# Gelu written back into the PSUM bank of its product, in an attention and mixture-of-experts layer

## The chip, the cores and the metric

The kernel runs on one core of one Trainium2 chip. The metric is the device time of one launch in microseconds, the median of several runs.

## The reference

One layer works on x of shape 4 x 512 x 128 (four batches of 512 tokens, 128 features), all in fp32:

```python
h = _layernorm(x) * (1 + ca) + sa
x = x + ga * attention(h)                   # one head, softmax(q k^T / sqrt(128)) v
h = _layernorm(x) * (1 + cb) + sb
sh = gelu(h @ sw1 + sb1);  shared_out = sh @ sw2 + sb2
h1 = gelu(einsum('td,edh->teh', h, rw1) + rb1)          # E = 8 experts, hidden size 256
expert_out = einsum('teh,ehd->ted', h1, rw2) + rb2
mixed = einsum('ted,te->td', expert_out, weights)       # the two largest router probabilities
x = x + gb * (shared_out + mixed)
```

The scales and shifts (sa, ca, ga, sb, cb, gb) come from a small modulation product per batch. Every token goes through all eight experts, and the router's weight, zero for six of them, is multiplied in.

## The kernel before, in words

The features lie on the 128 partitions and a batch's 512 tokens along the free dimension. fp32 products are made of three matmuls at the fast fp32r rate: each operand is split into a coarse part (hi) and a fine part (lo), and `product` (line 927) adds hi x hi, hi x lo and lo x hi in one PSUM bank. A matmul of such a product has 512 columns.

The first stage is attention, over four batches in half-batches. The last stage is the experts: 4 batches x 9 experts (the shared one first) x 2 halves of the hidden size are 72 steps, K = 0 to 71, with `b, k = divmod(K, 18)`. `k < HC` (HC = 2) is the shared expert. A step K goes through these functions:

- TensorE, `hidden(K)` (line 1079): the product of w1 and the normalised tokens h2, into one of four banks, `hid_ps[K % AHEAD]`, AHEAD = 4 (banks 0 to 3).
- ScalarE, `gelus(K)` (line 538): gelu with its bias, from that bank into a ring of SL = 4 tiles in SBUF, `act_sb` (the memory of the attention's `p_sb`).
- VectorE, `weigh(K)` (line 853), not for the shared expert: the tile times the router's weight of this expert (`wb`, spread over the partitions by a DMA), into `t_sb`, a second ring of four in SBUF (`pt_sb` in the profile).
- ScalarE, `split_hi(K)` (line 549): the coarse part `t_hi`, from `t_sb`, or for the shared expert from `act_sb`.
- VectorE, `split_lo(K)` (line 867): the fine part `t_lo`.
- TensorE, `accumulate(K)` (line 1096): the product of w2 and t, added up over the 18 steps of a batch in one bank.

Each engine takes its instructions in the order in which they are written and waits at semaphores; nothing else orders the work. For step K of the loop TensorE's order is hidden(K+4), then transposes or router products of a later batch where they fall due, then accumulate(K). ScalarE's is gelus(K+1), `h2_make` of a later batch where due, split_hi(K). VectorE's is weigh(K+1), one or two small steps of the next batch's routing, split_lo(K).

Around the seam between the stages the order is written out by hand. Before the loop stand hidden(0) to hidden(3) between the last projections and context products of attention. In step K = 1 TensorE also makes the transposes of batch 2's normalised tokens (`n2_transposes`, line 997; `H2_LATE = ((B - 2, 1), ...)`), and ScalarE its `h2_make` (line 486) in its step K = 3, ahead of split_hi(3). VectorE, before its loop, makes `weights_t(0)`, split_lo(0), and the last half-batch's residual and statistics; weigh(2) and split_lo(1) come in step K = 1.

A bank of `hid_ps` is free for hidden(K+4) when gelu(K) has run: `pe.wait_ge(gelu_ready, K - AHEAD + 1)` (line 1092). The ring slot of a gelu is free when step K - 4 was multiplied, or for the shared expert split (lines 541 to 546).

Of the kernel before, what the change touches and what calls it, by code (L numbers as in the profile page):

```python
# [7 lines left out]
ALU = mybir.AluOpType  # L8
ACT = mybir.ActivationFunctionType
# [6 lines left out]
def adaln_attention_moe(nc, x, early, late, router_b, w1, w2, rb2, out):  # L16
# [21 lines left out]
    HC = w1.shape[2] // P  # L38
    NK = NE * HC
# [11 lines left out]
    AHEAD = 4  # L51
# [6 lines left out]
    with ExitStack() as ctx:  # L58
        def sb(name, shape, dt=F32):
            return ctx.enter_context(nc.sbuf_tensor(name, shape, dt))  # L60

        def sem(name):
            return ctx.enter_context(nc.semaphore(name))

        def full(t):

            return t.bitcast(F32)
# [11 lines left out]
        b1 = late_sb[:, o:o + NK].rearrange("p (e c) -> p e c", c=HC); o += NK  # L79
# [58 lines left out]
        p_sb = sb("p_sb", [P, T, S])  # L138
# [15 lines left out]
        wb = (wb_even, w_sb[:, 0:E * S].rearrange("p (e s) -> p e s", e=E))  # L154
# [4 lines left out]
        h2_lo = sb("h2_lo", [P, B, S], F32R)  # L159
        SL = 4  # L160

        act_sb = p_sb
        t_sb = pt_sb[:].rearrange("p a k q -> p (a k q)").rearrange("p (a s) -> p a s", a=SL)
        t_hi = sb("t_hi", [P, SL, S], F32R)
        t_lo = sb("t_lo", [P, SL, S], F32R)
# [6 lines left out]
        hid_ps = bank[0:AHEAD]  # L172
# [93 lines left out]
        gelu_ready = sem("gelu_ready")  # L266
        wt_stored = sem("wt_stored")
        wb_in = {e: sem(f"wb_in{e}") for e in range(1, NE)}
        weighed_ready = sem("weighed_ready")
        t_hi_ready = sem("t_hi_ready")  # L270
        t_lo_ready = sem("t_lo_ready")
# [15 lines left out]
        def weighed(K):  # L287

            b, k = divmod(K, NK)
            return b * (NK - HC) + max(0, k + 1 - HC)  # L290
# [146 lines left out]
        def _(act):  # L437
# [73 lines left out]
            for u in range(U + 1):  # L511
                b, first = u // HB, u % HB == 0
# [25 lines left out]
            def gelus(K):  # L538
                b, k = divmod(K, NK)
                act.wait_ge(hidden_ready, K + 1)  # L540
                if K >= SL:
                    if (K - SL) % NK < HC:
                        act.wait_ge(t_hi_ready, K - SL + 1)
                        act.wait_ge(t_lo_ready, K - SL + 1)
                    else:
                        act.wait_ge(weighed_ready, weighed(K - SL))
                act.activation(act_sb[:, K % SL], hid_ps[K % AHEAD][:], ACT.Gelu, bias=b1[:, k // HC, k % HC:k % HC + 1]).then_inc(gelu_ready, 1)  # L547

            def split_hi(K):
                k = K % NK  # L550
                if k < HC:
                    act.wait_ge(gelu_ready, K + 1)
                else:
                    act.wait_ge(weighed_ready, weighed(K))
                if K >= SL:
                    act.wait_ge(accumulated, K - SL + 1)
                    act.wait_ge(t_lo_ready, K - SL + 1)
                src = act_sb if k < HC else t_sb
                act.activation(t_hi[:, K % SL], src[:, K % SL], ACT.Copy).then_inc(t_hi_ready, 1)  # L559

            def weight_rows(b):
                act.wait_ge(wst_transposed, b + 1)
# [12 lines left out]
            weight_rows(0)  # L575
            router_exp(1)
            gelus(0)
            gelus(1)
            c_evict(U - 1)
            for K in range(B * NK):  # L580
                b, k = divmod(K, NK)
                if 2 <= K + 1 < B * NK:
                    gelus(K + 1)
                for late, when in H2_LATE:
                    if K == when + 2:
                        h2_make(late)
                split_hi(K)
                if b + 1 < B and k == WT_AT[b > 0] + 2:
                    weight_rows(b + 1)
                if b and k == 2:  # L590
                    y_evac(b - 1)
# [5 lines left out]
        def _(dve):  # L597
# [216 lines left out]
            for u in range(U + 1):  # L814
                b, first = u // HB, u % HB == 0
# [37 lines left out]
            def weigh(K):  # L853
                b, k = divmod(K, NK)
                if k < HC:
                    return
                e = k // HC
                dve.wait_ge(gelu_ready, K + 1)
                dve.wait_ge(wb_in[e], 16 * (b + 1))
                if K >= SL:  # L860
                    dve.wait_ge(t_hi_ready, K - SL + 1)
                    dve.wait_ge(t_lo_ready, K - SL + 1)
                elif K == HC:
                    dve.wait_ge(context_ready, U)
                dve.tensor_tensor(t_sb[:, K % SL], act_sb[:, K % SL], wb[b % 2][:, e - 1], ALU.mult).then_inc(weighed_ready, 1)  # L865

            def split_lo(K):
                k = K % NK
                dve.wait_ge(t_hi_ready, K + 1)
                if K >= SL:  # L870
                    dve.wait_ge(accumulated, K - SL + 1)
                src = act_sb if k < HC else t_sb
                dve.tensor_tensor(t_lo[:, K % SL], src[:, K % SL], full(t_hi[:, K % SL]), ALU.subtract).then_inc(t_lo_ready, 1)  # L873

            def output(b):
                dve.wait_ge(y_transposed, b + 1)
# [13 lines left out]

            weights_t(0)
            split_lo(0)
            residual(U - 1)
            stats2(U - 1)
            for K in range(B * NK):
                b, k = divmod(K, NK)
                if K + 1 < B * NK:
                    weigh(K + 1)
                if b + 1 < B:
                    if b and k == ROUTE_AT:  # L900
                        route = router_steps(b + 1)
                    if b == 0 or k >= ROUTE_AT:
                        next(route, None)
                if K:
                    split_lo(K)
                for late, when in LOGITS_LATE:
                    if K == when + 1:
                        router_logits(late)
                if b + 1 < B:
                    if b and k >= ROUTE_AT:  # L910
                        next(route, None)
                    if k == WT_AT[b > 0] + 3:
                        weights_t(b + 1)
                if NORM2_LAST <= K < NORM2_LAST + T:
                    norm2(B - 1, K - NORM2_LAST)
                for late, when in H2_LO_LATE:
                    if K == when:
                        h2_split_lo(late)
                if b and k == 6:
                    output(b - 1)  # L920
# [5 lines left out]
        def _(pe):  # L926
            def product(ps, lhs, rhs, start=True, stop=True):

                pe.matmul(ps, lhs[0], rhs[0], start=start, stop=False)  # L929
                pe.matmul(ps, lhs[0], rhs[1], start=False, stop=False)  # L930
                return pe.matmul(ps, lhs[1], rhs[0], start=False, stop=stop)  # L931
# [114 lines left out]
            for u in range(U + 1):  # L1046
                b, first = u // HB, u % HB == 0
# [31 lines left out]
            def hidden(K):  # L1079
                b, k = divmod(K, NK)  # L1080
                e, c = divmod(k, HC)
                if k == 0:
                    pe.wait_ge(h2_hi_ready, b + 1)
                    pe.wait_ge(h2_lo_ready, b + 1)
                if b == 0 and c == 0:
                    pe.wait_ge(w_lo_ready, e + 1)
                if K < 2:
                    pe.wait_ge(probs_ready, T * B - 1 + K)
                elif K < AHEAD:
                    pe.wait_ge(pt_ready, T * B - 3 + K)  # L1090
                else:
                    pe.wait_ge(gelu_ready, K - AHEAD + 1)
                cs = slice(c * P, (c + 1) * P)
                product(hid_ps[K % AHEAD][:], (w1_hi[:, e, cs], w1_lo[:, e, cs]), (h2_hi[:, b], h2_lo[:, b])).then_inc(hidden_ready, 1)

# [41 lines left out]
            w_transposes(0)  # L1137
            router(1)
            hidden(0)
            hidden(1)  # L1140
            project_out(U - 2)
            context(U - 1)
            hidden(2)
            hidden(3)
            project_out(U - 1)
            for K in range(B * NK):
                b, k = divmod(K, NK)
# [47 lines left out]
```

## Time and profile before

| | us |
|---|---|
| median of 3 runs | 174.95 (174.9 to 174.95) |
| the profiled execution | 174.82 |
| its span, first to last instruction | 172.8 |

Busy over the span: TensorE 160.5 us (93%), VectorE 143.9 (83%), ScalarE 135.6 (78%), GpSimd 54.4 (31%). PE is TensorE's matmuls, PEld its weight loads, DVE is VectorE, ACT ScalarE, POOL GpSimd. A row of a timeline gives the start in us from the span's start, the length in us, the engine, the line, the operation, what it writes and reads with its shape, and how many instructions are merged in it. What stands in square brackets is the engine's idle time before the instruction and what ended it. Matmuls overlap, so that one takes 0.40 us in its row while the next starts 0.23 us later. Buffers stand without their numbers: `bank` is any PSUM bank; `h_hi,w_hi` marks the first matmul of hidden, `t_hi,w_hi` the first of accumulate.

### The profile page before, as it was taken

Reading aid. Unit: us, or ns where it says so; the run is one execution under the profiler, and the core shown is the slowest. Engines: PE = TensorE matmul, PEld = TensorE weight load, DVE = VectorE, ACT = ScalarE, POOL = GpSimd, SP = SyncE. Lnnn points to the kernel's source line nnn. Section 1 sums busy time; section 2 is a strip of 40 time slices with the busy share of each in tenths; the row PEclk is TensorE's granted clock in tenths of the full one; section 3 lists DMA queues with packets and bytes.
Section 4 is the critical chain, followed back from the end, with each engine's and each line's share of the span. In section 5 each row is a group of like instructions: output and inputs, shape, how many; then the busy total and the mean of one; then the engine's idle time right before and its main releaser. Section 6 shows DMA issues by size and latency. Waiting matters only on the chain.

```text
span 172.8 us, 2942 instructions
## 1 busy us (share of the span) xinstructions
PE 160.5 (93%) x781; PEld 131.3 (76%) x781; DVE 143.9 (83%) x395; ACT 135.6 (78%) x255; POOL 54.4 (31%) x62
## 2 busy tenths in 40 slices
PE   0599999999999987999999999999999999999992
PEld 0587888888889755888878877888888888888860
DVE  2799777765897699999589998998899987989971
ACT  2147997997969929998869679989878899978852
POOL 3246597774999611000096000019100000000000
PEclk9999999999999999999999999999999999999998
DMA  5980000000000491000194010059110048110001
GB/s 189 397 347 2 0 4 0 2 0 4 0 2 0 119 298 73 4 0 2 36 303 156 0 61 0 3 171 272 51 61 0 0 124 312 57 61 2 0 0 61
DMA packets 6751, 13.71 MB, mean 79 GB/s; under 512 B 920, under 2 KB 1328, under 8 KB 6480
## 3 DMA queue, kind: packets, MB, share of 16 engines
q1 hardware_dynamic: 6736, 13.54, 22.8%
q8 instruction: 6, 0.10, 0.2%
q14 instruction: 9, 0.07, 0.2%
HBM read 12.42 MB, written 1.11 MB: 78 GB/s over the span
## 4 chain that ended last, share of the span: by engine, by line
PE 79%; POOL 8%; DVE 7%; ACT 2%; DMA 1%; issue 1%; DVEq 0%; POOLq 0%
PE bank L929 22%; PE bank L931 21%; PE bank L930 21%; PE bank L983 4%; PE bank L970 3%; POOL rstd L361 2%; PE bank L940 2%; POOL w_lo L398 2%; POOL w_lo L399 2%; DMA x_sb<-x 1%; PE bank L1019 1%; PE bank L994 1%; DVE stats L600 1%; DVE x_sb L654 1%; PE bank L1035 1%
## 5 line engine op out<-in xcount | busy, mean ns | idle before, releaser
L547 ACT ACTIVATE p_sb<-bank,late_sb 128x512 f32<-128x512 f32 x72 | 49.0, 683 | 4.3 <-PE bank L931 3.8
L559 ACT ACTIVATE t_hi<-pt_sb 128x512 fp32r<-128x512 f32 x64 | 40.3, 630 | 11.1 <-DVE pt_sb L865 10.4
L873 DVE TENSOR_TENSOR t_lo<-pt_sb,t_hi 128x512 fp32r<-128x512 f32 x64 | 43.8, 684 | 1.4 <-ACT t_hi L559 1.1
L929 PE MATMUL bank<-t_hi,w_hi 128*128 128x512 f32 x72 | 29.5, 410 | 1.5 <-DVE t_lo L873 1.3
L929 PE MATMUL bank<-h_hi,w_hi 128*128 128x512 f32 x72 | 29.1, 404 | 0.0
L931 PE MATMUL bank<-h_hi,w_lo 128*128 128x512 f32 x72 | 28.5, 395 | 0.0
L931 PE MATMUL bank<-t_hi,w_lo 128*128 128x512 f32 x72 | 28.4, 395 | 0.0
L930 PE MATMUL bank<-t_lo,w_hi 128*128 128x512 f32 x72 | 28.4, 395 | 0.0
L930 PE MATMUL bank<-h_lo,w_hi 128*128 128x512 f32 x72 | 28.4, 395 | 0.0
L390 POOL TENSOR_TENSOR ex<-euler,le 128x32 f32<-128x32 f32 x2 | 12.8, 6380 | 43.4 <-DVE le L687 43.4
L865 DVE TENSOR_TENSOR pt_sb<-p_sb,wb_even 128x512 f32<-128x512 f32 x32 | 21.9, 683 | 1.7 <-ACT p_sb L547 1.7
L865 DVE TENSOR_TENSOR pt_sb<-p_sb,w_sb 128x512 f32<-128x512 f32 x32 | 22.0, 687 | 1.5 <-ACT p_sb L547 0.7
L929 PEld LDWEIGHTS bank<-t_hi,w_hi 128*128 128x128 f32 x72 | 13.5, 188 | 6.8 <-ACT t_hi L559 2.1
L640 DVE TENSOR_REDUCE nmax<-bank 128x1 f32<-128x512 f32 x16 | 10.9, 687 | 7.3 <-PE bank L931 7.2
L931 PEld LDWEIGHTS bank<-t_hi,w_lo 128*128 128x128 f32 x72 | 13.5, 188 | 3.3
L931 PEld LDWEIGHTS bank<-h_hi,w_lo 128*128 128x128 f32 x72 | 13.5, 188 | 3.2
L929 PEld LDWEIGHTS bank<-h_hi,w_hi 128*128 128x128 f32 x72 | 13.6, 188 | 3.0
L930 PEld LDWEIGHTS bank<-h_lo,w_hi 128*128 128x128 f32 x72 | 13.6, 188 | 3.0
L930 PEld LDWEIGHTS bank<-t_lo,w_hi 128*128 128x128 f32 x72 | 13.6, 188 | 2.5
L983 PE MATMUL bank<-pt_sb,n_sb 128*128 128x256 f32 x64 | 15.1, 379 | 0.0
L469 ACT ACTIVATE p_sb<-bank,nmax 128x512 f32<-128x512 f32 x16 | 11.0, 689 | 2.6 <-DVE nmax L640 2.5
L361 POOL TENSOR_TENSOR rstd<-ve,half 128x4 f32<-128x4 f32 x8 | 8.5, 1068 | 13.8 <-DVE ve L609 13.6
(129 smaller groups left out, 269.9 us busy)
## 6 DMA issues: line engine op xcount, KB each, us to landing
wb_even<-wt_dram SPq DMA_DIRECT2D x16, 256.0 KB, 5.3
w_sb<-wt_dram SPq DMA_DIRECT2D x16, 256.0 KB, 5.6
w_sb<-w SPq DMA_DIRECT2D x2, 1152.0 KB, 7.7
x_sb<-x SPq DMA_DIRECT2D x4, 256.0 KB, 4.0
out<-x_sb SPq DMA_DIRECT2D x3, 256.0 KB, 2.0
early_sb<-early SPq DMA_DIRECT2D x1, 386.0 KB, 3.3
out<-x_sb SPq DMA_DIRECT2D x2, 128.0 KB, 1.7
late_sb<-late SPq DMA_DIRECT2D x1, 205.5 KB, 3.4
```

What stands on the lines that cost most here:

```text
L361: pool.tensor_tensor(rstd[:, n, b], ve[:, n, b], half[:], ALU.pow).then_inc(rss, 1)
L390: pool.tensor_tensor(ex[:, b], euler[:], le[:, b], ALU.pow).then_inc(router_exp_ready, 1)
L469: act.activation(p_sb[:, t], s_ps[n % 2][:], ACT.Exp, bias=nmax[:, b, t:t + 1], accum_out=rsum[:, b, t:t + 1]).then_inc(probs_ready, 1)
L547: act.activation(act_sb[:, K % SL], hid_ps[K % AHEAD][:], ACT.Gelu, bias=b1[:, k // HC, k % HC:k % HC + 1]).then_inc(gelu_ready, 1)
L559: act.activation(t_hi[:, K % SL], src[:, K % SL], ACT.Copy).then_inc(t_hi_ready, 1)
L640: dve.tensor_reduce(nmax[:, n // T, n % T:n % T + 1], s_ps[n % 2][:], AX.X, ALU.max, negate=True).then_inc(row_max_ready, 1)
L865: dve.tensor_tensor(t_sb[:, K % SL], act_sb[:, K % SL], wb[b % 2][:, e - 1], ALU.mult).then_inc(weighed_ready, 1)
L873: dve.tensor_tensor(t_lo[:, K % SL], src[:, K % SL], full(t_hi[:, K % SL]), ALU.subtract).then_inc(t_lo_ready, 1)
L929: pe.matmul(ps, lhs[0], rhs[0], start=start, stop=False)
L930: pe.matmul(ps, lhs[0], rhs[1], start=False, stop=False)
L931: return pe.matmul(ps, lhs[1], rhs[0], start=False, stop=stop)
L983: i = pe.matmul(c_ps[:, 0:HT * P], n_sb[:, b, k], pt_sb[:, u % 2, k], start=(k == 0), stop=(k == T - 1))
```

## The change

ScalarE writes the gelu back into the bank that it reads, in place. The multiply, and for the shared expert both splits, read it there. The ring `act_sb` and the waits for its slots are gone. A bank is now free for hidden(K+4) when step K was multiplied, or, for the shared expert, when both splits have run. The order of the instructions on each engine is unchanged.

```diff
-        act_sb = p_sb
...
                 act.wait_ge(hidden_ready, K + 1)
-                if K >= SL:
-                    if (K - SL) % NK < HC:
-                        act.wait_ge(t_hi_ready, K - SL + 1)
-                        act.wait_ge(t_lo_ready, K - SL + 1)
-                    else:
-                        act.wait_ge(weighed_ready, weighed(K - SL))
-                act.activation(act_sb[:, K % SL], hid_ps[K % AHEAD][:], ACT.Gelu, bias=b1[:, k // HC, k % HC:k % HC + 1]).then_inc(gelu_ready, 1)
+                act.activation(hid_ps[K % AHEAD][:], hid_ps[K % AHEAD][:], ACT.Gelu, bias=b1[:, k // HC, k % HC:k % HC + 1]).then_inc(gelu_ready, 1)
...
-                src = act_sb if k < HC else t_sb
-                act.activation(t_hi[:, K % SL], src[:, K % SL], ACT.Copy).then_inc(t_hi_ready, 1)
+                src = hid_ps[K % AHEAD][:] if k < HC else t_sb[:, K % SL]
+                act.activation(t_hi[:, K % SL], src, ACT.Copy).then_inc(t_hi_ready, 1)
...
-                dve.tensor_tensor(t_sb[:, K % SL], act_sb[:, K % SL], wb[b % 2][:, e - 1], ALU.mult).then_inc(weighed_ready, 1)
+                dve.tensor_tensor(t_sb[:, K % SL], hid_ps[K % AHEAD][:], wb[b % 2][:, e - 1], ALU.mult).then_inc(weighed_ready, 1)
...
-                src = act_sb if k < HC else t_sb
-                dve.tensor_tensor(t_lo[:, K % SL], src[:, K % SL], full(t_hi[:, K % SL]), ALU.subtract).then_inc(t_lo_ready, 1)
+                src = hid_ps[K % AHEAD][:] if k < HC else t_sb[:, K % SL]
+                dve.tensor_tensor(t_lo[:, K % SL], src, full(t_hi[:, K % SL]), ALU.subtract).then_inc(t_lo_ready, 1)
...
                     pe.wait_ge(pt_ready, T * B - 3 + K)
+                elif (K - AHEAD) % NK < HC:
+                    pe.wait_ge(t_hi_ready, K - AHEAD + 1)
+                    pe.wait_ge(t_lo_ready, K - AHEAD + 1)
                 else:
-                    pe.wait_ge(gelu_ready, K - AHEAD + 1)
+                    pe.wait_ge(weighed_ready, weighed(K - AHEAD))
```

## Rows read from the trace of the kernel before

**Rows 1.** Windows: stretch, length, busy (instructions) of PE, PEld, DVE, ACT, POOL; clock; DMA.

```profile
60.00:65.60 5.60, 3.96 (x20) 2.55 (x18) 5.46 (x23) 2.51 (x6) 1.36 (x1) 1.00 0.91 304
65.60:164.40 98.80, 98.61 (x444) 79.34 (x445) 91.19 (x199) 85.61 (x144) 12.81 (x3) 1.00 0.23 74
90.00:96.00 6.00, 6.00 (x27) 4.85 (x26) 6.00 (x15) 5.51 (x11) 3.61 (x1) 1.00 0.41 155
```

**Rows 2.** The chain that ended last, share of the span by line.

```profile
PE bank L929 22%; PE bank L931 21%; PE bank L930 21%; PE bank L983 4%; PE bank L970 3%; POOL rstd L361 2%; PE bank L940 2%; POOL w_lo L398 2%; POOL w_lo L399 2%; DMA x_sb<-x 1%; PE bank L1019 1%; PE bank L994 1%; DVE stats L600 1%; DVE x_sb L654 1%; PE bank L1035 1%
```

**Rows 3.** Timeline of TensorE, 61 to 69 us.

```profile
61.31 0.47 PE L929 MATMUL bank<-h_hi,w_hi 128*128 128x512 f32 x1
...
62.58 0.47 PE L929 MATMUL bank<-t_hi,w_hi 128*128 128x512 f32 x1 [0.33 <-DVE t_lo L873]
...
63.36 0.40 PE L929 MATMUL bank<-h_hi,w_hi 128*128 128x512 f32 x1
...
64.06 0.60 PE L1008 MATMUL bank<-ident,n_sb 128*128 128x128 f32 x4
65.64 0.48 PE L929 MATMUL bank<-t_hi,w_hi 128*128 128x512 f32 x1 [0.97 <-DVE t_lo L873]
...
66.42 0.39 PE L929 MATMUL bank<-h_hi,w_hi 128*128 128x512 f32 x1
...
68.28 0.40 PE L931 MATMUL bank<-h_hi,w_lo 128*128 128x512 f32 x1
68.76 0.47 PE L929 MATMUL bank<-t_hi,w_hi 128*128 128x512 f32 x1
```

**Rows 4.** Timeline of VectorE, 61 to 69 us.

```profile
61.76 0.68 DVE L873 TENSOR_TENSOR t_lo<-p_sb,t_hi 128x512 fp32r<-128x512 f32 x1
...
64.11 0.68 DVE L865 TENSOR_TENSOR pt_sb<-p_sb,wb_even 128x512 f32<-128x512 f32 x1
...
64.81 0.68 DVE L873 TENSOR_TENSOR t_lo<-p_sb,t_hi 128x512 fp32r<-128x512 f32 x1
...
67.92 0.69 DVE L873 TENSOR_TENSOR t_lo<-pt_sb,t_hi 128x512 fp32r<-128x512 f32 x1 [0.43 <-ACT t_hi L559]
```

**Rows 5.** Groups by shape: busy us, mean ns of one, idle before and its enders.

```profile
L547 ACT ACTIVATE p_sb<-bank,late_sb 128x512 f32<-128x512 f32 x72 | 49.0, 683 | 4.3 <-PE bank L931 3.8
L559 ACT ACTIVATE t_hi<-pt_sb 128x512 fp32r<-128x512 f32 x64 | 40.3, 630 | 11.1 <-DVE pt_sb L865 10.4
L477 ACT ACTIVATE pt_sb<-bank 128x512 f32<-128x512 f32 x16 | 9.4, 591 | 0.3
...
L865 DVE TENSOR_TENSOR pt_sb<-p_sb,wb_even 128x512 f32<-128x512 f32 x32 | 21.9, 683 | 1.7 <-ACT p_sb L547 1.7
...
L879 DVE TENSOR_TENSOR x_sb<-bank,x_sb 128x512 f32<-128x512 f32 x3 | 2.1, 684 | 0.7 <-PE bank L1124 0.7
```

**Rows 6.** Timeline of VectorE at the seam of batches 0 and 1.

```profile
87.04 0.68 DVE L865 TENSOR_TENSOR pt_sb<-p_sb,wb_even 128x512 f32<-128x512 f32 x1
...
89.51 0.69 DVE L873 TENSOR_TENSOR t_lo<-p_sb,t_hi 128x512 fp32r<-128x512 f32 x1 [0.40 <-ACT t_hi L559]
```

**Rows 7.** Timeline of TensorE at the same seam.

```profile
89.26 0.40 PE L929 MATMUL bank<-h_hi,w_hi 128*128 128x512 f32 x1
...
90.66 0.40 PE L929 MATMUL bank<-h_hi,w_hi 128*128 128x512 f32 x1
```

**Rows 8.** Chain in order of time: router products and n2 transposes without a wait.

```profile
85.05 0.79 PE bank L1019 x8
...
103.47 0.44 PE bank L1008 x4
```

**Rows 9.** Timeline of ScalarE, 65 to 68 us.

```profile
65.93 0.77 ACT L493 ACTIVATE h<-bank,cols,cb 128x512 f32<-128x512 f32 x1
...
67.27 0.62 ACT L559 ACTIVATE t_hi<-pt_sb 128x512 fp32r<-128x512 f32 x1
```

**Rows 10.** Chain in order of time, at the end of the expert stage.

```profile
164.71 0.70 ACT p_sb L547
```

## The prediction

> **What bounds the kernel now.** I read the windows first. From 60.0 to 65.6 us TensorE (PE) is busy 3.96 of 5.60 us and VectorE (DVE) 5.46: in this passage between attention and experts VectorE sets the pace. From 65.6 to 164.4 us TensorE is busy 98.61 of 98.80, VectorE 91.19, ScalarE (ACT) 85.61, all at full granted clock [rows 1]. So in the expert stage a helper's saved time is worth nothing on average, and a delay of TensorE is paid in full, since there is almost no idle time in which to make it up. The chain of work that ended last agrees: its three longest items, 64% of the span, are the matmuls of the split products [rows 2].
>
> Then the timelines, for what each moved wait meets. I number the products as the kernel does (K = 0 to 71; K = 0, 1, 18, 19, 36, 37, 54, 55 belong to the shared expert, which has no multiply). TensorE's queue is hidden(4), accumulate(0), hidden(5), four transposes of n2, accumulate(1), hidden(6) and so on. In the rows hidden(4) starts at 61.31, accumulate(0) at 62.58, hidden(5) at 63.36, the transposes at 64.06, and then TensorE idles until accumulate(1) at 65.64 [rows 3]. VectorE gives the reason: the fine part t_lo(0) ends at 61.76 + 0.68 = 62.44, t_lo(1) at 64.81 + 0.68 = 65.49 [rows 4]. Each accumulate starts 0.14 to 0.15 us after its fine part ends. So hidden(4) and hidden(5) now run in time that is idle anyway.
>
> **The change, part by part.**
>
> 1. *ScalarE's wait for a ring slot goes.* It was for the multiply or the two splits of K - 4. Costed at 0: of the gelus' 4.3 us of idle time 3.8 are put down to TensorE's product [rows 5], which they still wait for, and none to a slot.
>
> 2. *hidden(K+4) waits for the multiply of K (or both splits), no longer for the gelu.* For the 64 multiplied products this adds nothing: VectorE's queue is weigh(K+1), split_lo(K), so weigh(K) precedes t_lo(K-1), for which accumulate(K-1), ahead of hidden(K+4) on TensorE, has already waited. The closest case is K = 17: weigh ends at 87.04 + 0.68 = 87.72 [rows 6], hidden(21) starts at 89.26 [rows 7], 1.5 us later. For the shared products of later batches, t_lo(18) ends at 89.51 + 0.69 = 90.20 [rows 6], and hidden(22) starts at 90.66 [rows 7]: 0.46 to spare, 0.3 after the release; the other five have more.
>
> K = 0 and 1 are the ones that pay. hidden(4) cannot start before t_lo(0): 62.58 instead of 61.31. accumulate(0) follows at about 63.3 and ends near 64.0, still before 65.49; this delay falls into the idle time and costs nothing by itself. But hidden(5) must wait for t_lo(1), so it starts at 65.64 where accumulate(1) started before. Queued behind it: the four transposes and accumulate(1). Their price: hidden(5) took 64.06 - 63.36 = 0.70 us [rows 3], the same four transposes without a wait 0.44 [rows 8]: accumulate(1) starts **1.14 us later**, about 66.78. t_lo(1) itself doesn't move: it is behind the residual, the statistics and weigh(2) in a VectorE queue that needs neither of the delayed products.
>
> Who waits for the transposes: ScalarE's h2_make, which ran at 65.93 and stands ahead of split_hi(3) at 67.27 [rows 9]. The transposes' results come at 66.42 + 0.60 = 67.02, so h2 starts near 67.05, 1.12 later; t_hi(3) is 1.12 later, t_lo(3), which already waited 0.43 us for it at 67.92 [rows 4], too, and accumulate(3) goes from 68.76 to 69.88. TensorE alone, with a restart of 0.08 (62.58 to 63.36 is 0.78 [rows 3]), would be there at 66.78 + 0.08 + 4 x 0.70 = 69.66. Both ways the shift is **1.0 to 1.15 us; I take 1.12**. From there all three engines are late together, as before relative to each other.
>
> Is it made up later? 65.64 to about 164.5 is 98.9 us. TensorE's work in it: 400 matmuls of 512 columns at 0.70 / 3 = 0.233 us, 93.3; seven groups of four transposes at 0.44, 3.1; two router groups at 0.79, 1.6 [rows 8]: 98.0. Only 0.9 us is not work, part of it restarts that stay. The waits in it are for VectorE (0.25 us before accumulate(3): 68.28 + 0.23 to 68.76 [rows 3]), which is shifted as well. I take 0 recovered, 0.4 as bound.
>
> 3. *Gelu writes a bank instead of SBUF.* No row has ScalarE writing a bank. Reading one instead of SBUF made a copy 39 ns shorter (591 against 630) [rows 5]. Bounds: 0.04 us shorter, or, if reading and writing one bank took turns, 683 ns doubled. The nearest row of an engine that reads and writes one bank is TensorE: two of a product's three matmuls add onto their bank at the same 0.233 spacing. So I take 0.03 shorter. In the stage this is hidden by TensorE (ScalarE has 98.80 - 85.61 = 13.2 us free, 0.19 per gelu [rows 1]); at the end the last gelu stands alone on the chain (164.71 [rows 10]): -0.03.
>
> 4. *The multiply, and eight t_hi and t_lo, read a bank.* VectorE's add from a bank and SBUF took 684 ns, the multiply from SBUF alone 683 [rows 5]: 0. Bounds: 0.04 us either way per multiply, the size of ScalarE's difference. The Trainium skill (Perfetto Trace Analysis, Optimizing Scalar/DVE Operations) speaks against this edit: about 125 ns of access overhead for VectorE on PSUM against 60 on SBUF, and for ScalarE the reverse, 51 against 93. By it the multiplies alone would add an estimated 64 x 0.065 = 4.2 us of VectorE time; the rows show no such difference for VectorE and agree for ScalarE.
>
> Sum: 1.12 - 0.03 = +1.1 on the profiled execution's 174.82 us, 175.9; the median of the three runs is 0.13 higher, so **176.0 us**.
>
> **Rivals.**
>
> *Not slower: the loss is made up.* Place: TensorE's waits for VectorE in the expert stage. Should VectorE not be shifted with TensorE, the late products would find their fine parts ready and the 0.9 us above would shrink; with the shorter last gelu that leaves about +0.2: 175.1. It decides once 0.8 us of those 0.9 are waits for VectorE. For it: VectorE is busy 6.00 of 6.00 us from 90 to 96 [rows 1]. Against it: h2_make carries the shift to ScalarE and VectorE within three products, and VectorE later waits for TensorE's router as well. 0.07.
>
> *VectorE becomes the bound.* If the multiply from a bank is longer by the 0.04 us, it costs where VectorE is full: 4 multiplies in those 6 us, 0.2, up to all 64, 2.6. VectorE has 7.6 us free over the stage [rows 1], so nearer the lower: +0.7, 176.7. The rule of the Trainium skill's page above (Perfetto Trace Analysis) points this way. Against it: 684 and 683. 0.05.
>
> *The clock falls.* TensorE's idle time before 65.64 grows: 61.3 to 62.58 and 64.0 to 65.64 lie bare. The granted clock was 1.00 there [rows 1], but with some 1.5 us less of such idle time. At 1.2 GHz a 512-column matmul takes twice 0.233; 6 of them at that level, a number that no row gives, cost 1.4: 177.4. 0.04.
>
> *In-place gelu at half rate.* 0.68 us more per gelu, against 0.19 free: ScalarE becomes the bound from there, and the stage grows by 68 x 0.49 = 33 us, 209. Against it: TensorE's accumulating matmuls. 0.04.
>
> **How the numbers follow.** Forecast 0.80, by itself 175.5 (0.4 recovered, 0.1 gained elsewhere) to 176.4. The range takes in the VectorE case: 175.5 to 176.9. 0.2% of this kernel, 0.35 us, is about what a measurement can tell from no change, so "same" is 174.6 to 175.3. The first rival (0.07) and the lowest 0.01 of the forecast give 0.05 there and 0.03 below (should VectorE gain as well). Slower: the rest, 0.92.
>
> **What would show it.** Right: hidden(4) starts 0.14 us after t_lo(0) ends; hidden(5) about 0.15 after t_lo(1), at about 65.6; accumulate(1) near 66.8; h2_make near 67.05; accumulate(3) near 69.9; the same 1.1 at the last gelu; the multiply at 0.68, gelu at 0.65 us; TensorE's busy time over the passage unchanged, its idle time 1.1 longer. Wrong: a multiply of 0.72 or more with TensorE waiting on it in the stage; a gelu near 1.3 us; a granted clock below 1.00 in the passage; or a shift of 1.1 at accumulate(3) that shrinks by the last gelu.

## The result and the profile after

The changed kernel takes 176.09 us (median of 5 runs, 175.52 to 176.3) against 174.95 before: a ratio of 1.0063, 95% interval 1.0047 to 1.008. It is slower by 1.1 us. The profiled execution took 175.72 us, its span is 173.8.

The groups by shape come first (after the bar: busy us, mean ns of one, idle time before and what ended it). They answer to [rows 5].

```profile
L540 ACT ACTIVATE bank<-bank,late_sb 128x512 f32<-128x512 f32 x72 | 47.1, 655 | 4.5 <-PE bank L924 3.9
L552 ACT ACTIVATE t_hi<-pt_sb 128x512 fp32r<-128x512 f32 x64 | 40.3, 630 | 11.6 <-DVE pt_sb L858 10.6
L476 ACT ACTIVATE pt_sb<-bank 128x512 f32<-128x512 f32 x16 | 9.4, 591 | 0.1
L552 ACT ACTIVATE t_hi<-bank 128x512 fp32r<-128x512 f32 x8 | 4.8, 594 | 0.0
...
L858 DVE TENSOR_TENSOR pt_sb<-bank,w_sb 128x512 f32<-128x512 f32 x32 | 21.9, 684 | 1.5 <-ACT bank L540 0.7
L858 DVE TENSOR_TENSOR pt_sb<-bank,wb_even 128x512 f32<-128x512 f32 x32 | 21.8, 681 | 1.8 <-ACT bank L540 1.8
```

Two groups of the kernel before that [rows 5] does not have, for the comparison:

```profile
L559 ACT ACTIVATE t_hi<-p_sb 128x512 fp32r<-128x512 f32 x8 | 5.0, 622 | 0.0
L865 DVE TENSOR_TENSOR pt_sb<-p_sb,w_sb 128x512 f32<-128x512 f32 x32 | 22.0, 687 | 1.5 <-ACT p_sb L547 0.7
```

The instructions themselves became shorter or stayed: the gelu in place takes 655 ns, 28 less than into SBUF, and the multiply from a bank 684 (with `w_sb`) and 681 (with `wb_even`), where it took 687 and 683. So the 1.1 us are not in them.

The windows show where they are. The first is the passage, the second the expert stage of the same length as in [rows 1], moved by 1.0 us.

```profile
60.00:66.60 6.60, 3.79 (x18) 2.49 (x17) 6.46 (x24) 2.73 (x5) 1.01 (x1) 1.00 0.83 276
66.60:165.40 98.80, 98.65 (x447) 79.43 (x446) 90.02 (x197) 84.60 (x143) 11.24 (x2) 1.00 0.22 73
```

The stage is as full as before (98.65 of 98.80 us). In the passage TensorE is idle 6.60 - 3.79 = 2.81 us, where it was 5.60 - 3.96 = 1.64, 1.17 more. Its timeline there answers to [rows 3]:

```profile
62.49 0.47 PE L922 MATMUL bank<-h_hi,w_hi 128*128 128x512 f32 x1 [1.02 <-DVE t_lo L866]
...
63.26 0.39 PE L922 MATMUL bank<-t_hi,w_hi 128*128 128x512 f32 x1
...
65.53 0.47 PE L922 MATMUL bank<-h_hi,w_hi 128*128 128x512 f32 x1 [1.42 <-DVE t_lo L866]
...
66.30 0.60 PE L1001 MATMUL bank<-ident,n_sb 128*128 128x128 f32 x4
66.66 0.48 PE L922 MATMUL bank<-t_hi,w_hi 128*128 128x512 f32 x1
...
69.77 0.47 PE L922 MATMUL bank<-t_hi,w_hi 128*128 128x512 f32 x1
```

hidden(4) and hidden(5) now stand behind t_lo(0) and t_lo(1), and the two idle stretches are 1.02 and 1.42 us. VectorE's and ScalarE's timelines, for [rows 4] and [rows 9]:

```profile
61.66 0.68 DVE L866 TENSOR_TENSOR t_lo<-bank,t_hi 128x512 fp32r<-128x512 f32 x1
...
64.70 0.68 DVE L866 TENSOR_TENSOR t_lo<-bank,t_hi 128x512 fp32r<-128x512 f32 x1
...
68.94 0.69 DVE L866 TENSOR_TENSOR t_lo<-pt_sb,t_hi 128x512 fp32r<-128x512 f32 x1 [1.56 <-ACT t_hi L552]
```

```profile
66.94 0.78 ACT L492 ACTIVATE h<-bank,cols,cb 128x512 f32<-128x512 f32 x1 [1.04 <-PE bank L1001]
...
68.29 0.62 ACT L552 ACTIVATE t_hi<-pt_sb 128x512 fp32r<-128x512 f32 x1
```

Runs differ by a few tenths ahead of the passage (t_lo(0) ends at 62.34 here, 62.44 before), so from here on the passage is given by one length that is free of that: from the end of t_lo(0) to the start of accumulate(3). Before it is 68.76 - 62.44 = 6.32 us, now 69.77 - 62.34 = 7.43: 1.11 longer.

### The profile page after: what moved, and what is told of

Same layout as the page of the kernel before. It is cut to its first block, busy times and chain, and to the rows that moved or that the text cites. A ratio compares the mean times of both kernels' runs of the same rounds, so it can differ in the third digit from the quotient of the medians.

```text
span 173.8 us, 2881 instructions
## 1 busy us (share of the span) xinstructions
PE 160.7 (92%) x781; PEld 131.5 (76%) x781; DVE 143.5 (83%) x395; ACT 134.8 (78%) x255; POOL 52.5 (30%) x62
## 3 DMA queue, kind: packets, MB, share of 16 engines
HBM read 12.42 MB, written 1.11 MB: 78 GB/s over the span
## 4 chain that ended last, share of the span: by engine, by line
PE 82%; POOL 8%; DVE 6%; DMA 1%; issue 1%; ACT 0%; POOLq 0%; DVEq 0%
PE bank L922 22%; PE bank L923 21%; PE bank L924 21%; PE bank L976 4%; PE bank L963 3%; POOL rstd L360 2%; PE bank L933 2%; POOL w_lo L397 2%; POOL w_lo L398 2%; DMA x_sb<-x 1%; PE bank L1012 1%; PE bank L987 1%; DVE stats L593 1%; DVE x_sb L647 1%; PE bank L1028 1%
## 5 line engine op out<-in xcount | busy, mean ns | idle before, releaser
L540 ACT ACTIVATE bank<-bank,late_sb 128x512 f32<-128x512 f32 x72 | 47.1, 655 | 4.5 <-PE bank L924 3.9
L389 POOL TENSOR_TENSOR ex<-euler,le 128x32 f32<-128x32 f32 x2 | 11.2, 5622 | 46.4 <-DVE le L680 46.4
L858 DVE TENSOR_TENSOR pt_sb<-bank,wb_even 128x512 f32<-128x512 f32 x32 | 21.8, 681 | 1.8 <-ACT bank L540 1.8
L858 DVE TENSOR_TENSOR pt_sb<-bank,w_sb 128x512 f32<-128x512 f32 x32 | 21.9, 684 | 1.5 <-ACT bank L540 0.7
L976 PEld LDWEIGHTS bank<-pt_sb,n_sb 128*128 128x128 f32 x64 | 11.5, 190 | 1.2
```

Source lines behind the costliest of these rows:

```text
L389: pool.tensor_tensor(ex[:, b], euler[:], le[:, b], ALU.pow).then_inc(router_exp_ready, 1)
L540: act.activation(hid_ps[K % AHEAD][:], hid_ps[K % AHEAD][:], ACT.Gelu, bias=b1[:, k // HC, k % HC:k % HC + 1]).then_inc(gelu_ready, 1)
L858: dve.tensor_tensor(t_sb[:, K % SL], hid_ps[K % AHEAD][:], wb[b % 2][:, e - 1], ALU.mult).then_inc(weighed_ready, 1)
L976: i = pe.matmul(c_ps[:, 0:HT * P], n_sb[:, b, k], pt_sb[:, u % 2, k], start=(k == 0), stop=(k == T - 1))
```

## The experiments

The time of a kernel is the median of its runs, and lengths inside it come from its profiled execution; "before" is the unchanged kernel on the same chip in the same hour (174.85, 174.71 and 174.84 in the three sets).

### The two gelus ahead of the passage back in SBUF

```diff
+        IN_SBUF = (0, 1)
+        def gelu_of(K):
+            return p_sb[:, K % SL] if K in IN_SBUF else hid_ps[K % AHEAD][:]
...
+                elif K - AHEAD in IN_SBUF:
+                    pe.wait_ge(gelu_ready, K - AHEAD + 1)
```

> The changed kernel, but the gelus of K = 0 and 1 go to SBUF as before, so that hidden(4) and hidden(5) wait for the gelu alone. Theory (the loss is these two waits): hidden(5) starts again about 0.9 us after t_lo(0) ends, accumulate(3) comes 6.3 us after t_lo(0) ends (before 6.32, changed 7.43), and the time is 174.9 us, at most 0.1 below the kernel before, although 70 of 72 gelus and all multiplies use the banks. Rival (the bank operands cost time in the expert stage): the time stays near 176.0.

Measured: 174.69 us against 174.85, ratio 0.9989 (0.998 to 0.9997). The passage is 6.32 us, hidden(5) starts at 63.17, 0.9 us after t_lo(0) ends at 62.26:

```profile
62.40 0.47 PE L926 MATMUL bank<-t_hi,w_hi 128*128 128x512 f32 x1 [0.34 <-DVE t_lo L870]
...
63.17 0.39 PE L926 MATMUL bank<-h_hi,w_hi 128*128 128x512 f32 x1
...
63.87 0.60 PE L1005 MATMUL bank<-ident,n_sb 128*128 128x128 f32 x4
65.45 0.47 PE L926 MATMUL bank<-t_hi,w_hi 128*128 128x512 f32 x1 [0.99 <-DVE t_lo L870]
...
68.58 0.47 PE L926 MATMUL bank<-t_hi,w_hi 128*128 128x512 f32 x1
```

So 70 gelus in their banks and all 64 multiplies from banks cost nothing. Whether they gain the 0.16 us is not shown: with 71 gelus in the banks, in the next but one experiment, the ratio is 0.9999.

### The waits alone, without a bank operand

This is the kernel before, with its ring.

```diff
+                elif (K - AHEAD) % NK < HC:
+                    pe.wait_ge(t_hi_ready, K - AHEAD + 1)
+                    pe.wait_ge(t_lo_ready, K - AHEAD + 1)
                 else:
-                    pe.wait_ge(gelu_ready, K - AHEAD + 1)
+                    pe.wait_ge(weighed_ready, weighed(K - AHEAD))
```

> The kernel before, with its ring in SBUF, and only TensorE's waits of the changed kernel. Theory: all of the loss comes back without any bank operand: accumulate(3) 7.4 us after t_lo(0) ends, time 176.1 us. Rival (bank operands): time 174.95 us as before.

Measured: 175.89 us, ratio 1.0061 (1.0048 to 1.0074); the passage is 70.10 - 62.65 = 7.45 us:

```profile
61.97 0.68 DVE L873 TENSOR_TENSOR t_lo<-p_sb,t_hi 128x512 fp32r<-128x512 f32 x1
```

```profile
65.85 0.47 PE L929 MATMUL bank<-h_hi,w_hi 128*128 128x512 f32 x1 [1.42 <-DVE t_lo L873]
...
70.10 0.48 PE L929 MATMUL bank<-t_hi,w_hi 128*128 128x512 f32 x1
```

The whole loss comes with the waits: 1.0 us here. The bank operands add nothing that can be measured: with the old waits for K = 0 and 1 the ratio is 0.9989, with the new waits it is 1.0063 with the operands and 1.0061 without.

### One of the two at a time

`IN_SBUF = (1,)`, then `IN_SBUF = (0,)`.

> The changed kernel, but the gelu of K = 1 alone goes to SBUF, so that hidden(5) waits for its gelu only, while hidden(4) still waits for t_lo(0). Theory (the whole loss is hidden(5); hidden(4) moves into idle time): accumulate(0) 0.92 us after t_lo(0) ends as in the changed kernel, but accumulate(3) at 6.3; time 174.7 us, as with both in SBUF (174.69). Rival (either wait costs its 0.7 us): accumulate(3) at 6.9, 175.3.

> The changed kernel, but the gelu of K = 0 alone goes to SBUF. Theory: nothing is gained, accumulate(3) 7.4 us after t_lo(0) ends, time 175.9 to 176.1 us. Rival (either wait costs): 6.9 and 175.3.

With K = 1 alone in SBUF: 174.73 us, ratio 0.9999 (0.999 to 1.0008), passage 6.31 us, although accumulate(0) comes 0.92 us after t_lo(0), which ends at 62.67, instead of 0.14:

```profile
63.59 0.40 PE L926 MATMUL bank<-t_hi,w_hi 128*128 128x512 f32 x1
...
65.86 0.47 PE L926 MATMUL bank<-t_hi,w_hi 128*128 128x512 f32 x1 [0.27 <-DVE t_lo L870]
...
68.98 0.47 PE L926 MATMUL bank<-t_hi,w_hi 128*128 128x512 f32 x1
```

The delay of hidden(4) is free, as forecast; the price is hidden(5)'s.

With K = 0 alone in SBUF: 176.67 us, ratio 1.0112, 0.6 us more than was expected and 1.4 more than the rival has. hidden(5) starts 3.19 us after t_lo(0) ends, as in the changed kernel, but accumulate(3) only at 8.62. The windows of 2 us (columns as in [rows 1]) tell why:

```profile
62.00:64.00 2.00, 0.95 (x4) 0.48 (x3) 1.90 (x12) 0.00 (x0) 0.01 (x1) 1.00 1.00 352
64.00:66.00 2.00, 0.62 (x2) 0.55 (x3) 2.00 (x6) 1.18 (x2) 1.00 (x1) 0.75 0.61 235
66.00:68.00 2.00, 2.00 (x8) 1.69 (x7) 1.23 (x3) 0.11 (x1) 0.00 (x0) 0.50 0.01 4
68.00:70.00 2.00, 2.00 (x9) 1.58 (x8) 0.12 (x1) 1.97 (x4) 0.00 (x0) 0.89 0.00 0
```

The granted clock falls to 0.50, the level of 1.2 GHz, for about 3.4 us (0.25, 0.50 and 0.11 of these windows, doubled, times 2 us). It falls while TensorE stands idle in one piece, since hidden(4) and accumulate(0) have both run early:

```profile
65.38 0.77 PE L926 MATMUL bank<-h_hi,w_hi 128*128 128x512 f32 x1 [2.10 <-DVE t_lo L870]
65.95 0.63 PE L927 MATMUL bank<-h_lo,w_hi 128*128 128x512 f32 x1
66.37 0.63 PE L928 MATMUL bank<-h_hi,w_lo 128*128 128x512 f32 x1
```

In windows of 0.5 us the fall comes at 65.0, ahead of the end of the idle stretch:

```profile
64.50:65.00 0.50, 0.00 (x0) 0.00 (x0) 0.50 (x3) 0.42 (x1) 0.50 (x1) 1.00 0.92 352
65.00:65.50 0.50, 0.12 (x1) 0.15 (x1) 0.50 (x2) 0.50 (x2) 0.00 (x1) 0.52 0.36 135
```

The matmuls of hidden(5) start 0.42 us apart and not 0.23. The kernel was run again, together with one that fills the idle stretch: the transposes of step K = 1 stand ahead of hidden(5) there and are made four times over.

```diff
+            def n2_transposes(b, times=1):
...
+                for t in list(range(T)) * times:
...
+                if K == H2_LATE[0][1]:
+                    n2_transposes(H2_LATE[0][0], 4)
                 if n < B * NK:
                     hidden(n)
...
-                for late, when in H2_LATE:
-                    if K == when:
-                        n2_transposes(late)
```

> The same kernel as before (K = 0 alone in SBUF) on the same chip as the filled one. Theory: the clock falls behind the idle stretch again, accumulate(3) 8.6 us after t_lo(0) ends, 176.5 us. Rival (a chance event of one chip): clock 1.00, accumulate(3) at 7.4, 176.0.

> The kernel with K = 0 alone in SBUF (176.67 us, its granted clock at the lower level for 3.4 us behind TensorE's idle stretch of 2.1 us), with the n2 transposes ahead of hidden(5) and made four times over, 1.8 us of TensorE work in that stretch; the three extra rounds write the same values again. Theory (the extra 0.6 us of that kernel over the changed one came from the clock, and the clock from the idle stretch): the clock stays at 1.00 through the passage, hidden(5) still starts 0.15 us after t_lo(1), accumulate(3) comes 6.8 us after t_lo(0) ends as with the transposes first, time 175.1 us. Rival (the fall has another cause, such as the order of hidden(4) itself): the clock falls again and the time is 176 us or more.

The same kernel again: 176.28 us, but its profiled execution kept a clock of 1.00 through the passage, which then is 7.44 us, the changed kernel's. The idle stretch is the same:

```profile
66.10 0.47 PE L926 MATMUL bank<-h_hi,w_hi 128*128 128x512 f32 x1 [2.10 <-DVE t_lo L870]
```

```profile
64.00:66.00 2.00, 0.00 (x0) 0.00 (x0) 1.97 (x10) 0.71 (x2) 1.01 (x1) 1.00 0.90 331
66.00:68.00 2.00, 1.90 (x10) 1.63 (x11) 1.95 (x5) 0.96 (x2) 0.00 (x0) 1.00 0.07 28
```

So the fall comes in some executions only, and what was expected of this run came true in two of its six executions, not in the profiled one. Over both sets of six runs the mean granted clock tells them apart: seven runs with 0.989 or 0.990 took 176.40 to 177.17 us (median 177.01), five with 0.998 or 0.999 took 175.90 to 176.38 (median 176.01, within 0.1 of the changed kernel's time). Without the fall, then, K = 0 in SBUF gains nothing, as the theory had it; with it 1.0 us goes in addition.

The filled kernel: the clock stays at 1.00 in the profiled execution, its passage is 6.77 us, as expected. Its time, 175.82 us, is 0.7 above what was expected and below the rival's 176. In the profiled execution (176.31) the end after the last gelu is longer, 8.85 us against 8.09 in the changed kernel, and none of that is in the passage. It lies in the store of the output: SyncE's two issues take 1.58 us together there and 0.81 in the changed kernel. Why is not shown, nor whether the other runs had it. Its seven runs' mean clocks lie from 0.993 to 0.999. A fall of 3.4 us to half the clock lowers the mean over 174.7 us by 0.010, to 0.990 or less, so none of them had one, against two of six of the unfilled kernel on the same chip and five of six on the other. This supports the idle stretch as the cause of the fall, and it speaks against the order of hidden(4), which is the same in both. With so few runs it does not settle it.

### The transposes ahead of hidden(5)

```diff
+                if K == H2_LATE[0][1]:
+                    n2_transposes(H2_LATE[0][0])
                 if n < B * NK:
                     hidden(n)
+                if K == H2_LATE[1][1]:
+                    n2_transposes(H2_LATE[1][0])
...
-                for late, when in H2_LATE:
-                    if K == when:
-                        n2_transposes(late)
```

> The changed kernel, with the four n2 transposes of step K = 1 ahead of hidden(5) on TensorE. Theory: they run in the idle time before t_lo(1), so accumulate(1) is late by hidden(5) alone, 0.70 instead of 1.14 us, and h2_make is not late at all; accumulate(3) had 0.3 us of waiting before, so it is late by about 0.46, 6.8 us after t_lo(0) ends; time 175.4 us. Rival (it is the two waits as such, whatever is queued behind them): 176.0.

Measured: 175.08 us, ratio 1.0014 (1.0005 to 1.0023); passage 6.76 us, as expected. What is queued behind the waiting product is a part of the price. The time is better than expected by 0.3. The passage is 0.44 us longer than before, but from accumulate(3) to the last gelu it is 95.78 us, and before 164.71 - 68.76 = 95.95. This is not a delay made up: 0.05 of these 0.17 us come with the banks in kernels that are not late, too (see below), and accumulate(3) starts here without a wait, so that its second matmul follows after 0.23 us and not after 0.30, as it did before.

### The second fine part earlier on VectorE

```diff
             split_lo(0)
+            split_lo(1)
             residual(U - 1)
             stats2(U - 1)
...
-                if K:
+                if K > 1:
                     split_lo(K)
```

> The changed kernel, with split_lo(1) ahead of the last residual on VectorE, right behind split_lo(0). Theory: t_lo(1) ends at about 63.0 instead of 65.4, before TensorE comes to hidden(5), so the wait costs nothing; accumulate(1) near 65.1, accumulate(3) is held by t_lo(3) as before, 6.3 us after t_lo(0) ends; time 174.9 us, with every bank operand and every wait of the change kept. Rival (bank operands, or the bank held longer in general): 176.0.

Measured: 175.29 us, ratio 1.0025 (1.0015 to 1.0035). It takes away 0.7 of the 1.1 us, not all. hidden(5) does start at once (1.62 us after t_lo(0) ends) and accumulate(1) at 2.67, 0.5 earlier than before the change, yet the passage is 6.91 us. What I had left out stands on ScalarE:

```profile
65.64 0.64 ACT L552 ACTIVATE t_hi<-pt_sb 128x512 fp32r<-128x512 f32 x1 [3.77 <-DVE pt_sb L858]
66.17 0.64 ACT L540 ACTIVATE bank<-bank,late_sb 128x512 f32<-128x512 f32 x1
66.74 0.77 ACT L492 ACTIVATE h<-bank,cols,cb 128x512 f32<-128x512 f32 x1
67.55 0.63 ACT L494 ACTIVATE h_hi<-h 128x512 fp32r<-128x512 f32 x1
68.08 0.61 ACT L552 ACTIVATE t_hi<-pt_sb 128x512 fp32r<-128x512 f32 x1
```

split_hi(2) waits 3.77 us for weigh(2), which the moved split put 0.6 us later. gelu(4), h2_make and t_hi(3) queue behind it, and TensorE waits 0.79 us for t_lo(3):

```profile
69.57 0.47 PE L923 MATMUL bank<-t_hi,w_hi 128*128 128x512 f32 x1 [0.79 <-DVE t_lo L866]
```

### Both moved: a version faster than either kernel

ScalarE's wait is long enough to hold h2_make whole, if the transposes are made before it. So three things move: the transposes ahead of hidden(4) (step K = 0), ScalarE's h2_make(2), which follows `H2_LATE`, ahead of split_hi(2), and the second fine part as in the last experiment.

```diff
-    H2_LATE = ((B - 2, 1), (B - 1, 26))
+    H2_LATE = ((B - 2, 0), (B - 1, 26))
...
             split_lo(0)
+            split_lo(1)
             residual(U - 1)
...
-                if K:
+                if K > 1:
                     split_lo(K)
...
+                if K == H2_LATE[0][1]:
+                    n2_transposes(H2_LATE[0][0])
                 if n < B * NK:
                     hidden(n)
+                if K == H2_LATE[1][1]:
+                    n2_transposes(H2_LATE[1][0])
...
-                for late, when in H2_LATE:
-                    if K == when:
-                        n2_transposes(late)
```

> The changed kernel with split_lo(1) right behind split_lo(0) on VectorE, the n2 transposes of batch 2 ahead of hidden(4) on TensorE and h2_make(2) ahead of split_hi(2) on ScalarE, where it was idle for 3.1 us. Theory (split_lo(1) early gained only part because the multiply of K = 2 came 0.6 us later and held up gelu(4), h2_make and t_hi(3) on ScalarE): with h2_make out of that queue t_lo(3) is ready in time, accumulate(3) at 5.9 us after t_lo(0) ends, 0.4 earlier than in the kernel before; time 174.4 us, faster than both. Rival (weigh(2) itself, late by 0.6, holds accumulate(2)): accumulate(3) at 6.5 or later, 175.0 or more.

> The kernel before, ring in SBUF, with the same three moves. Theory: the end of the passage is now set by VectorE and ScalarE, not by the moved waits, so it lands within 0.1 us of the version in the banks, 174.5 us, rather above it, by what the shorter gelu gives in the stage and at the end. Rival (the ring is the better place once the passage is mended): 174.2 or less, 0.2 us and more below the version in the banks.

In the banks: 174.36 us against 174.71, ratio 0.9977 (0.9967 to 0.9987), passage 5.95 us. ScalarE's timeline shows h2_make inside what was idle time. TensorE waits 0.46 us at accumulate(2), for its fine part, and reaches accumulate(3) without a wait:

```profile
62.72 0.78 ACT L492 ACTIVATE h<-bank,cols,cb 128x512 f32<-128x512 f32 x1 [1.00 <-PE bank L1002]
63.53 0.63 ACT L494 ACTIVATE h_hi<-h 128x512 fp32r<-128x512 f32 x1
65.48 0.63 ACT L552 ACTIVATE t_hi<-pt_sb 128x512 fp32r<-128x512 f32 x1 [1.32 <-DVE pt_sb L858]
```

```profile
66.99 0.47 PE L923 MATMUL bank<-t_hi,w_hi 128*128 128x512 f32 x1 [0.46 <-DVE t_lo L866]
...
68.46 0.40 PE L923 MATMUL bank<-t_hi,w_hi 128*128 128x512 f32 x1
```

With the ring and the same moves: 174.32 us, ratio 0.9978 (0.9966 to 0.9989), passage 5.98 us. The two can't be told apart by time. With these three moves the place of the gelu no longer matters. Against the kernel before, the new order gains 0.4 us with the ring and 0.35 with the gelu in its bank, where the loss of the change is gone with it. The gain is small, but both intervals exclude 1, and the passage is shorter by as much (6.32 us before).

## Why the prediction was right

The forecast was 176.0 us, the measured median 176.09, inside 175.5 to 176.9. Step by step:

1. **The ring's waits on ScalarE** were costed at 0. The gelus' idle time is 4.5 us, 3.9 of it for TensorE, where it was 4.3 and 3.8.

2. **hidden(K+4)'s new wait.** For the multiplied products and the later shared ones it adds nothing: the stage has its old length and no wait of TensorE behind a fine part in it is longer. For K = 0 and 1 every time came as worked out, once the 0.10 us by which this execution's passage is earlier are taken off: hidden(5) 65.53 (forecast 65.64), accumulate(1) 66.66 (66.78), h2 66.94 (67.05), accumulate(3) 69.77 (69.88). That hidden(4)'s delay is free and hidden(5)'s is not was shown by the two kernels with one of them in SBUF (174.73 and, with the clock up, 176.01). One step of the working does not add up: it puts the shift at 1.0 to 1.15 "both ways", but TensorE alone gives 69.66 - 68.76 = 0.90. The other way, over the transposes, h2_make and t_lo(3), is the later one and sets the time, and the forecast used it: accumulate(3) starts at 69.77, 0.14 us after t_lo(3) ends (68.94 + 0.69), while the matmul ahead of it starts at 69.30.

3. **Made up later.** I took 0, and 0 it is. The shift is 1.01 us at accumulate(3) (69.77 against 68.76) and 0.97 at the last gelu (165.68 against 164.71), but this difference is not a delay made up. The last gelus of the changed kernel, of the one with both gelus in SBUF, which is not late, and of the one with the waits alone, which is late:

```profile
165.68 0.66 ACT L540 ACTIVATE bank<-bank,late_sb 128x512 f32<-128x512 f32 x1 [0.19 <-PE bank L924]
```

```profile
164.48 0.66 ACT L544 ACTIVATE bank<-bank,late_sb 128x512 f32<-128x512 f32 x1 [0.19 <-PE bank L928]
```

```profile
166.06 0.69 ACT L547 ACTIVATE p_sb<-bank,late_sb 128x512 f32<-128x512 f32 x1 [0.19 <-PE bank L931]
```

From accumulate(3) to the last gelu it is 95.9 us in the first two and 95.96 in the third, 95.95 in the kernel before. So these 0.05 us go with the gelus in the banks, late or not, and the shift stays whole. The first rival's mechanism does not show.

4. **The gelu in place**: 0.03 us less was forecast, 0.028 measured, and the end after the last gelu is 0.03 shorter (8.09 us against 8.12). Accumulating matmuls were the right row to go by: ScalarE, reading and writing one bank in one instruction, was no slower for it.

5. **The multiply from a bank**: 0 was forecast, 684 and 681 ns measured against 687 and 683 before. The Trainium skill (Perfetto Trace Analysis, Optimizing Scalar/DVE Operations) gives VectorE a larger access overhead on PSUM than on SBUF. That doesn't show in this multiply of one bank and one SBUF operand, and the trace decides. The same section of the Trainium skill gives ScalarE a lower overhead on PSUM. That does show: the shared products' t_hi took 594 ns from the bank, and 622 from SBUF before.

The rival of the falling clock did not come in the changed kernel: in its profile the clock is 1.00 through the passage and the stage, and its five runs' means are 0.995 to 0.999, where a fall left 0.990 or less. It came in a kernel of the experiments whose idle stretch is 2.10 us in one piece, where the changed kernel has 1.02 and 1.42. Its price in the prediction, 1.4 us for 6 matmuls at twice 0.233, was a little high: 1.18 in the passage (8.62 against 7.44), 1.0 in the median times, with matmuls 0.42 us apart.

What the prediction reasoned well and the first try at mending it did not is the same thing: who is queued behind the waiting instruction. For hidden(5) I counted the transposes and h2_make; for weigh(2), in the experiment with the earlier split, I left out ScalarE's queue and missed by 0.4 us.

## What to carry to other kernels

When a buffer is held for one more step, write down for each user of it whether the new release comes before something that the waiting engine waits for anyway. In the steady loop here the release was always there first, by 0.5 us or more (t_lo(18) ahead of hidden(22) is the closest), and the wait was free. Where the pipeline fills, the first two were not covered: one of them was free all the same, since TensorE idled behind it, and the other cost the work that had run in the idle time and what was queued behind it. A wait that can't be avoided is made cheap by bringing forward what releases it and by moving ahead of it what needs nothing from it, on every engine whose queue it blocks.

## What the runs showed of the hardware that I had not expected

In the kernel with K = 0 alone in SBUF, TensorE stood idle for 2.10 us in one piece, and in the first profiled execution the granted clock fell to 0.50 while it did, for about 3.4 us. In the second profiled execution the idle stretch was the same and the clock stayed at 1.00. By their mean clock seven of the twelve runs had such a fall; the others were 1.0 us faster in the median.
